# Two transformer layers on one core: the output projection's finish with one part per head, reordered openings, and weight sums spread over the first query stage

## The diff under test

It has three parts.

- In the finish TensorE does one part of the output projection per head where it did two, so parts 8 to 15 follow the last head where parts 12 to 15 did. ScalarE and VectorE make one copy of heads and one half tile of Wo per head, ahead of VectorE's copy of the head's result (`ot_place`).
- In the first quads (`early`, and `is_at(u, 0)`) the transposes of normalised keys, and what is made of them, stand one product later than before, and the squares of keys behind the copy of p6.
- In the first layer's query stage the four sums of weight blocks, and the hi and lo parts of all seven blocks, are spread from output 4 to 22; none is left for the first quad. In both layers T4 is summed ahead of T3; in the second layer T3 is made by VectorE.

```diff
-            pool.wait_ge(self.loaded[1], 16)
-            pool.wait_ge(self.summed, 3)
-            self.difference(self.low(self.T4), self.low(self.B21), self.low(self.T2))
+    def first_t3(self, dve):
+        dve.wait_ge(self.summed, 3)
+        self.quick_difference(self.low(self.T3), self.low(self.B22), self.low(self.T3))
...
     def first_lo(self, dve, n):
-        dve.wait_ge(self.summed, 4)
+        block = self.FIRST[n]
+        dve.wait_ge(self.summed, self.READ_BY[block])
...
-    SUM_AT = [OUTPUTS - 16 + n for n in (8, 9, 11, 12)]
-    HI_AT = [OUTPUTS - 16 + n for n in (9, 11, 13, 13, 14, 15)]
-    LO_AT = [OUTPUTS - 16 + n for n in (13, 14, 15)]
+    SUM_AT = (5, 7, 9, 11) if first else (8, 9, 11)
+    T3_AT = None if first else 13
+    HI_AT = (4, 6, 8, 10, 12, 14, 14) if first else (9, 11, 13, 13, 14, 15)
+    LO_AT = (6, 10, 12, 14, 16, 21, 22) if first else (13, 14, 15)
...
-    LATE = range(6, 7), range(3, 7)
+    LATE = (range(0), range(0)) if tail else (range(6, 7), range(3, 7))
...
+    def early(m):
+        return is_at(m, 0) or is_at(m, 1) or is_at(m, 2)
...
 # tensor, quad
-                kt(2 * m - 1, 1)
+                if not early(m):
+                    kt(2 * m - 1, 1)
                 pv(*summed_up(u, par, side, False), loads)
             wait_weights(kvw.T2)
             pe.wait_ge(p1_kept, m + 1)
             product(side, context.S2, kvw.T2, x_bank, False).then_inc(products, 1)
+            if early(m) and not is_at(m, 0):
+                kt(2 * m - 1, 1)
...
-            kt(2 * m, 0)
+            if not is_at(u, 0):
+                kt(2 * m, 0)
             pv(*summed_up(u, par, side, True), loads)
             wait_weights(kvw.T4)
             pe.wait_ge(u3_kept, m + 1)
             product(side, context.A22, kvw.T4, x_bank, False).then_inc(products, 1)
+            if is_at(u, 0):
+                kt(2 * m, 0)
...
 # tensor, finish
-                out.product(pe, 2 * j + 3)
+                out.product(pe, j + 3)
                 pv(a - 1, *((UNITS - 1, 1, j - 1) if j else (UNITS - 2, 0, UNIT_H - 1)), loads)
-                out.product(pe, 2 * j + 4)
             p_transpose(LAST + UNIT_H - 1, va_added, PAIRS, zbank)
-            out.product(pe, 2 * UNIT_H + 3)
+            out.product(pe, UNIT_H + 3)
             pv(LAST + UNIT_H - 1, UNITS - 1, 1, UNIT_H - 1, loads)
-            for i in range(2 * UNIT_H + 4, PARTS):
+            for i in range(UNIT_H + 4, PARTS):
                 out.product(pe, i)
...
 # scalar, finish
                 pt_copy(LAST + j - 1)
                 exponential(LAST + j, j)
-                out.make_hi(act, 2 * j + 4)
-                out.make_hi(act, 2 * j + 5)
                 divide(LAST + j, j)
-                for i in range(2 * j + 6, 2 * j + 8):
-                    wo.make_hi(act, i)
+                out.make_hi(act, j + 4)
+                wo.make_hi(act, j + 6)
...
             pt_copy(LAST + UNIT_H - 1)
-            for i in range(14, 16):
-                wo.make_hi(act, i)
-            out.make_hi(act, 12)
+            for q in range(8, 11):
+                out.make_hi(act, q)
+                if q == 10:
+                    out.make_hi(act, 11)
+                    out.make_hi(act, 12)
+                for i in range(2 * q - 6, 2 * q - 4):
+                    wo.make_hi(act, i)
...
 # vector, finish
                 maximum(a, j)
                 inverse_sum(a, j)
+                out.make_lo(dve, j + 4)
+                wo.make_lo(dve, j + 6)
                 ot_place(a - 1, *((UNITS - 1, 1, j - 1) if j else (UNITS - 2, 0, UNIT_H - 1)))
-                out.make_lo(dve, 2 * j + 4)
-                out.make_lo(dve, 2 * j + 5)
-                for i in range(2 * j + 6, 2 * j + 8):
-                    wo.make_lo(dve, i)
...
             tail_heads(LAST + UNIT_H - 1, zbank)
-            for i in range(14, 16):
-                wo.make_lo(dve, i)
-            ot_place(LAST + UNIT_H - 1, UNITS - 1, 1, UNIT_H - 1)
+            for q in range(8, 11):
+                out.make_lo(dve, q)
+                if q == 10:
+                    out.make_lo(dve, 11)
+                for i in range(2 * q - 6, 2 * q - 4):
+                    wo.make_lo(dve, i)
+                if q == 8:
+                    ot_place(LAST + UNIT_H - 1, UNITS - 1, 1, UNIT_H - 1)
             out.make_lo(dve, 12)
```

More of the change, by code:

```diff
@@ L228, in first_sum @@
         elif i == 2:
+            pool.wait_ge(self.loaded[1], 16)
             pool.wait_ge(self.summed, 2)
+            self.difference(self.low(self.T4), self.low(self.B21), self.low(self.T2))
+        else:
+            pool.wait_ge(self.summed, 3)
             self.difference(self.low(self.T3), self.low(self.B22), self.low(self.T3))
-        else:
-            pool.wait_ge(self.loaded[1], 16)
-            pool.wait_ge(self.summed, 3)
-            self.difference(self.low(self.T4), self.low(self.B21), self.low(self.T2))
+    def first_t3(self, dve):
+        dve.wait_ge(self.summed, 3)
+        self.quick_difference(self.low(self.T3), self.low(self.B22), self.low(self.T3))
     def first_hi(self, act, n):
@@ L241, in first_hi @@
         else:
-            act.wait_ge(self.summed, (self.T1, self.T2, self.T3, self.T4).index(block) + 1)
+            act.wait_ge(self.summed, (self.T1, self.T2, self.T4, self.T3).index(block) + 1)
         self.make_hi(block, self.low(block))
     def first_lo(self, dve, n):
-        dve.wait_ge(self.summed, 4)
+        block = self.FIRST[n]
+        dve.wait_ge(self.summed, self.READ_BY[block])
         dve.wait_ge(self.hi_ready, n + 1)
-        self.make_lo(self.FIRST[n], self.low(self.FIRST[n]))
+        self.make_lo(block, self.low(block))
     def turned_t1(self, dve):
@@ L689, in gpsimd @@
                 context.sums(pool, 0, 0)
-        for n in range(NN, OUTPUTS):
-            if n in SUM_AT:
-                kvw.first_sum(pool, SUM_AT.index(n))
     def tensor(pe):
@@ L855, in vector @@
                 normalise(n - 1)
+            if n == T3_AT:
+                kvw.first_t3(dve)
             for i, at in enumerate(LO_AT):
@@ L1631, in root, with split_queries @@
                                     ALU.pow).then_inc(k_rstd, 1)
-        def split_queries(u, par, n):
+        def split_queries(u, par, n, rooted):
             mine = qT[:, bass.ds(u, 1), :, :].rearrange("p b h q -> p (b h q)")
@@ L1642, in split_queries @@
             pool.wait_ge(q_hi, u + 1)
-            root(n, 0)
+            if not rooted:
+                root(n, 0)
             nc.gpsimd.tensor_tensor(flat(q[1]), mine, as_f32(flat(q[0])),
@@ L1663, in quad @@
                 kvw.turned_t3(pool)
+            if is_at(m, 1):
+                root(2 * m, 0)
             if prepared(hf, m + 1):
@@ L1670, in quad @@
             if side == 1:
-                split_queries(u, par, 2 * m)
+                split_queries(u, par, 2 * m, is_at(m, 1))
                 if tail:
@@ L1881, in square, with key_square @@
             nc.scalar.activation(sq[:], src, ACT.Square, scale=HD ** -0.5).then_inc(k_squared, 1)
+        def key_square(n, k, ready, m):
+            act.wait_ge(ready, m + 1)
+            square(n, kn[:, k, :])
         def quad(hf, b, par, cycle, u, side, m):
@@ L1899, in quad @@
                 pt_copy(summed_up(u, par, side, False)[0])
-            act.wait_ge(ka_added, m + 1)
-            square(2 * m, kn[:, 0, :])
-            if not is_at(m, 0):
+            if not early(m):
+                key_square(2 * m, 0, ka_added, m)
                 place_k(2 * m - 1, 3 - 2 * side, par if side else 1 - par, u if side else u - 1)
@@ L1907, in quad @@
             nc.scalar.activation(keep[:, 0, :], x_bank, ACT.Copy).then_inc(u2_kept, 1)
+            if early(m):
+                key_square(2 * m, 0, ka_added, m)
+                if not is_at(m, 0):
+                    place_k(2 * m - 1, 3 - 2 * side, par if side else 1 - par, u if side else u - 1)
             divide(x1, k1)
@@ L1924, in quad @@
             nc.scalar.activation(keep[:, 1, :], x_bank, ACT.Copy).then_inc(u3_kept, 1)
-            place_k(2 * m, 2 * side, par, u)
+            if not is_at(u, 0):
+                place_k(2 * m, 2 * side, par, u)
             exponential(x2, k2)
@@ L1934, in quad @@
             nc.scalar.activation(kn[:, 1, :], x_bank, ACT.Copy).then_inc(kb_kept, 1)
-            act.wait_ge(kb_kept, m + 1)
-            square(2 * m + 1, kn[:, 1, :])
+            key_square(2 * m + 1, 1, kb_kept, m)
+            if is_at(u, 0):
+                place_k(2 * m, 2 * side, par, u)
             divide(x2, k2)
@@ L1950, in finish @@
             out.make_hi(act, 2)
+            exponential(LAST - 1, UNIT_H - 1)
             out.make_hi(act, 3)
-            exponential(LAST - 1, UNIT_H - 1)
+            divide(LAST - 1, UNIT_H - 1)
             for i in range(4, 6):
                 wo.make_hi(act, i)
-            divide(LAST - 1, UNIT_H - 1)
             for j in range(UNIT_H):
@@ L2066, in quad @@
             if not is_at(m, 0):
```

(28 more changed lines are left out.)

## The computation

```python
# L0; L1 differs: kv is the context alone, and a mask is added to the scores
kv = concat([context, latents], 1)
q = rms_norm(split_heads(latents @ Wq), q_norm_w)      # 32 heads of 128
k = rms_norm(split_heads(kv @ Wk), k_norm_w)           # 8 key heads of 128
v = split_heads(kv @ Wv)
probs = softmax(q @ k.T / sqrt(128))
x = x + concat_heads(probs @ v) @ Wo
```

## Baseline

| | before |
|---|---|
| time, median of 3 | 1523.04 us (1520.77 to 1525.49) |
| profiled execution | 1521.05 us, span 1519.3 us |
| PE busy | 1434.1 us, 94% of the span |
| PEld busy | 1204.3 us, 79% |
| DVE busy | 1013.1 us, 67% |
| ACT busy | 844.4 us, 56% |
| POOL busy | 413.2 us, 27% |
| mean granted TensorE clock | 0.984 |

### One profiled run, no edit

One profiled execution on the slowest core, in us unless ns is written; L12 is line 12 of the kernel. 1 busy time (PEld: TensorE's weight loads), 2 busy tenths in 40 slices (PEclk: granted clock), 3 DMA queues, 4 the chain that ended last, 5 costly groups with the idle time before them and its releaser, 6 DMA issues.

```text
span 1519.3 us, 23906 instructions
## 1 busy us (share of the span) xinstructions
PE 1434.1 (94%) x7942; PEld 1204.3 (79%) x7942; DVE 1013.1 (67%) x1833; ACT 844.4 (56%) x1476; POOL 413.2 (27%) x570
## 2 busy tenths in 40 slices
PE   8989999988999999779999999999899999978998
PEld 6857888877888888669777788887788888756887
DVE  6778788777666667538667655567656556737765
ACT  5755767664555556426446455556555555733443
POOL 3565445432223221005126222223112222001000
PEclk9999999999999999989999999999999999989999
DMA  8455444553434343246253434344234334423242
GB/s 284 147 201 193 142 181 149 209 187 94 135 120 141 114 154 117 83 145 205 82 193 136 145 119 134 129 153 152 98 118 132 127 129 145 140 78 104 84 166 97
DMA packets 65518, 215.14 MB, mean 142 GB/s; under 512 B 16976, under 2 KB 21840, under 8 KB 58160
## 3 DMA queue, kind: packets, MB, share of 16 engines
q1 hardware_dynamic: 65424, 213.95, 41.3%
HBM read 180.76 MB, written 33.16 MB: 141 GB/s over the span
## 4 chain that ended last, share of the span: by engine, by line
PE 78%; DVE 9%; POOL 3%; ACT 3%; issue 3%; DMA 3%; SPq 0%; DVEq 0%; POOLq 0%; ACTq 0%
PE g_kbanks L54 11%; PE g_kbanks L56 11%; PE g_kbanks L55 11%; PE g_pobanks L1744 7%; PE g_vbank L54 5%; PE g_vbank L55 4%; PE g_vbank L56 4%; PE g_ktbank L1756 4%; PE g_pobanks L1730 3%; PE g_sbank L1712 3%; PE g_sbank L54 2%; PE g_sbank L55 2%; PE g_sbank L56 2%; PE g_pobanks L54 1%; DVE c_wkv_r L215 1%
## 5 line engine op out<-in xcount | busy, mean ns | idle before, releaser
L54 PE MATMUL g_kbanks<-c_wkv_r,c_cT_r 128*128 128x512 f32 x768 | 318.6, 415 | 31.4 <-DVE c_wkv_r L475 16.1
L56 PE MATMUL g_kbanks<-c_wkv_r,c_cT_r 128*128 128x512 f32 x768 | 307.4, 400 | 0.0
L55 PE MATMUL g_kbanks<-c_wkv_r,c_cT_r 128*128 128x512 f32 x768 | 307.2, 400 | 0.0
L54 PEld LDWEIGHTS g_kbanks<-c_wkv_r,c_cT_r 128*128 128x128 f32 x768 | 148.1, 193 | 64.0 <-issue 17.0
L56 PEld LDWEIGHTS g_kbanks<-c_wkv_r,c_cT_r 128*128 128x128 f32 x768 | 147.6, 192 | 34.2
L55 PEld LDWEIGHTS g_kbanks<-c_wkv_r,c_cT_r 128*128 128x128 f32 x768 | 148.0, 193 | 27.5
L1627 POOL TENSOR_TENSOR c1a_ms<-c1a_ss,c_const 128x4 f32<-128x4 f32 x64 | 12.9, 201 | 350.1 <-DVE c1a_ss L2035 350.1
L54 PE MATMUL g_vbank<-c_wkv_r,c_cT_r 128*128 128x512 f32 x256 | 100.7, 393 | 0.6 <-DVE c0a_v L2090 0.6
L55 PE MATMUL g_vbank<-c_wkv_r,c_cT_r 128*128 128x512 f32 x256 | 100.9, 394 | 0.0
L56 PE MATMUL g_vbank<-c_wkv_r,c_cT_r 128*128 128x512 f32 x256 | 100.6, 393 | 0.0
L2041 DVE TENSOR_TENSOR c0a_kn<-c0a_kn,c0a_rstd 128x512 f32<-128x512 f32 x64 | 68.8, 1074 | 47.0 <-POOL c0a_rstd L1630 47.0
(11 more groups left out here) (541 smaller groups left out, 3805.9 us busy)
## 6 DMA issues: line engine op xcount, KB each, us to landing
c_cT_r<-ctx_split_dram SPq DMA_DIRECT2D x48, 1024.0 KB, 5.5
c_cT_r<-ctx_split_dram SPq DMA_DIRECT2D x48, 768.0 KB, 4.8
ctx_split_dram<-c_cT_r SPq DMA_DIRECT2D x16, 1792.0 KB, 7.0
c_wkv<-in_l_wo SPq DMA_DIRECT2D x16, 1024.0 KB, 4.9
g_stage<-in_l_wq SPq DMA_DIRECT2D x15, 1024.0 KB, 5.2
e_stage<-in_e_w SPq DMA_DIRECT2D x20, 768.0 KB, 4.2
c_wkv<-in_l_wkv SPq DMA_DIRECT2D x16, 512.0 KB, 6.2
c_cT<-in_ctx SPq DMA_DIRECT2D x32, 256.0 KB, 3.1
```

What stands on the lines that cost most here:

```text
L54: nc.tensor.matmul(out, a[0], b[1], start=start, stop=False, skip_group_check=reopen)
L55: nc.tensor.matmul(out, a[0], b[0], start=False, stop=False, skip_group_check=reopen)
L56: return nc.tensor.matmul(out, a[1], b[0], start=False, stop=stop, skip_group_check=reopen)
```

## On the chip

| | before | after |
|---|---|---|
| time, median | 1524.22 us (1520.77 to 1525.49) | 1478.05 us (1477.17 to 1479.28) |
| span of the profiled execution | 1519.3 us | 1475.4 us |
| TensorE busy | 1434.1 us | 1422.9 us |
| mean granted clock | 0.984 | 0.993 |

What follows compares the result with a forecast made beforehand. TensorE was taken as the bound (94% busy); 21 (finishes) + 6 (head copies) + 3 (next stages' start) + 5 (openings) - 2 (VectorE load) = 33 us gained, hence 1490 us, range 1476 to 1507.

Steps and rivals of the forecast that it cites:

- What bounds it: Whole kernel: TensorE, 94% busy, is the bound; a change pays where it waits or runs at the lower clock afterwards.
- Waits for the splits: Both output projections' finishes: TensorE waits 16.1 us for rests of weight halves and 9.1 us for rests of head copies.
- The sum for the finish itself: Both output projections' finishes: nearly all of 21 us lost there comes back, plus 6 of 9.1 us of head-copy waits.
- the 13 us lost in the second layer: Second layer's finish: 86 matmuls take 32 us against 18.7 at the earlier pace; 13.3 us lost, 9 counted.
- The lower clock behind a wait: Ends of both finishes: granted clock 0.77 and 0.84; the 11.8 and 13.3 us lost include the clock's share.
- Splits ahead: Both finishes: VectorE makes rests behind an earlier head's result copy; splits ahead and one part per head regain nearly 21 us.
- The next block's start: Stages after the finishes: loads released by the last head start earlier and shorten the next stages' start by 3 us.
- The openings: Openings: moving transposes of normalised keys behind a product saves 5 of 7.7 us of TensorE's waits.
- the 2 us charged there: First query stage: five weight rests newly placed there load VectorE, a cost of 2 us.
- The strongest way to the other side: Finishes: TensorE again waits some 4 us at ten heads, 40 us lost against 33 gained, 1530 us; chance of slower 0.03.

## Afterwards

### Why the prediction was right in sign and range, and where its steps missed

The main cause is the finish of the two output projections, that is, the last heads interleaved with the 16 parts of the projection: with the new finish alone the kernel took 1479.1 us against 1524.7 us of before on the same chip, and with the new openings and weight sums alone 1525.2 us. It gains in three ways: TensorE no longer waits for the splits of Wo and of head copies, it keeps its clock, and the next block's loads are issued with eight parts of the projection left where four were left. The time came out at 1478.05 us, inside the range of 1476 to 1507 us but only 2 us above its lower end, and 12 us below the 1490 us that was named as likeliest, because two terms of the sum were mis-sized.

- **What bounds it: held.** TensorE was said to be the bound, and waits and the lower clock behind them the prize. In the two stretches from the last quad to the next LayerNorm TensorE's idle time fell by 31.4 us (36.9 to 5.5) and its busy time by 13.6 us for the same matmuls (806 and 800 records), at a granted clock of 0.92 and 0.93 before and 1.00 after. These 45 us are nearly the whole gain of 46.
- **Waits for the splits: held.** TensorE's waits for halves of Wo fell from 16.1 to 0.4 us, those for head copies from 9.1 to 1.1 us (forecast: 6 of the 9.1). The sum for the finish itself, 21 + 6 = 27 us, was borne out: with everything of after but the next block's loads held back to their old place, the kernel was 26.8 us faster than before. The match is partly luck. The prediction left 4 of the 13 us lost in the second layer out of this sum, as the next LayerNorm's wait; but that wait, 1372.2 to 1376.0 us, lies behind the stretch that was read, which ends at 1372 us.
- **The lower clock behind a wait: held.** With the four waits of about 4 us for halves of Wo (two in each finish) left in place but filled with matmuls into an unused bank the kernel took 1515.1 us, 9.5 us less, at a clock of 1.00 where 0.77 had been. A mean of 0.77 lies between the two levels, 2.4 and 1.2 GHz. The Trainium skill's page "TensorE: Matmul & The Clock Gate", section "What's actually happening", says that the throttled state is the default and that activity releases it; this run agrees with the second half, as throwaway matmuls alone kept the clock at 1.00.
- **"Splits ahead" as a reason: mostly wrong.** The prediction named the split's place behind the copy of an earlier head's result, beside the two parts a head. That order alone, with two parts per head, gave 4.5 us (1520.2 us); and with one part per head it can be turned back without loss (1478.2 us). What counts is the pace: one head copy and one half of Wo per head, and eight parts in place of four behind the last head (four more, not five as the prediction had it). Which of pace and number of parts behind the last head does more for the long waits was not separated. A half's rest takes VectorE 1.22 us in either order. The Trainium skill's page "VectorE: DVE Perf Modes", section "The TRN2 errata — SBUF-src ops pay a fixed extra latency per instruction", gives (N+151)/0.96 ns for such an operation, an estimate of 1224 ns at the 1024 elements of a half, and the trace agrees.
- **The next block's start: the term that was too small.** Forecast: 3 us, with no row behind it. The loads of the next block are issued behind the last head; before, four parts were left then, and ScalarE and VectorE, in order, stood at that block's first weight splits with the LayerNorm behind them, so TensorE waited 5.2 us in the first layer and 3.8 us in the second, and ran slower after (0.63 us a matmul where 0.39 had been). With everything of after but the loads held back until four parts are left, the kernel took 1497.0 us, 18.9 us more. The prediction saw the earlier loads, but took the wait in the second layer as the LayerNorm's own, and did not count that in the first.
- **The openings: the term that was too large.** Forecast: 5 us of 7.7 us of waits for normalised keys less 2 us for VectorE's load, 3 us in all; measured nothing (ratio 0.9999, interval 0.9988 to 1.001). The waits for keys in the two openings did fall, from 7.7 to 0.8 us. But TensorE's waits for ScalarE's copies of products (`c0a_keep`, `c1a_keep`) rose there from 1.1 to 7.4 us, for which the sum had no term, and 5.1 us of this is one wait in the first layer, with matmuls of 0.63 us behind it. The timeline of after:

```profile
110.17 1.01 POOL L1638 TENSOR_TENSOR c0a_rstd<-c0a_ms,c_const 128x4 f32<-128x4 f32 x1
...
111.14 3.46 POOL L405 TENSOR_TENSOR c_cT<-c_cT 128x256 f32<-128x256 f32 x4
...
113.83 1.86 ACT L413 ACTIVATE c_cT_r<-c_cT 128x768 fp32r<-128x768 f32 x2 [4.32 <-POOL c_cT L405]
...
115.60 0.58 ACT L1947 ACTIVATE c0a_keep<-g_kbanks 128x512 f32<-128x512 f32 x1
...
116.23 0.80 PE L54 MATMUL g_kbanks<-c_wkv_r,c_cT_r 128*128 128x512 f32 x1 [5.13 <-ACT c0a_keep L1947]
```

  ScalarE's split of the next context's sums stands ahead of its copy for TensorE, and TensorE waits for the copy. GpSimd makes these sums, from 111.14 us where it began at 108.66 us before. About 1.1 of these 2.5 us go back to the context's load, which is issued at 105.22 us instead of 104.08; the rest fits the keys' root (the first line), which GpSimd now takes ahead of the sums. In the first layer's query stage, too, TensorE's waits for rests of weights rose, from 2.2 to 3.9 us; the 2 us charged there are near this, for four rests newly placed and not five. This is read from the traces; no run took it back.
- **The strongest way to the other side** was that one part doesn't cover a head's chain of maximum, exponential and division, at 4 us a head. It does nearly: TensorE waits for a head's division 3.6 us in all of both finishes.

### What to carry to other kernels

Where a main engine's parts wait for preparations by others, spread parts and preparations evenly over the stretch, and leave enough ready work behind the last dependent step that the next stage's loads and splits land under it: here 18.9 of 46 us hung on loads that were released by that step. Count a wait of several microseconds on TensorE with the slower matmuls behind it. And ask of each removed wait what else in an in-order queue arrives just as late; in the openings other waits took the place of those removed, 6.3 us for 6.9.

### What the runs showed of the hardware that was not expected

Sixteen throwaway matmuls in each of four waits of 3.95 to 4.12 us made the kernel 9.5 us faster, though the useful work behind a wait starts no sooner for them. The run with VectorE's splits ahead, still with two parts per head, shows the other side: the matmuls behind a wait of 3.35 us took 0.63 us each (the first 0.76), where those ahead of it had taken 0.39. Behind the waits of 0.98 us for head copies in the kernel before they stayed at 0.39 us (the first 0.50).
